# Second attention of a four-block transformer kernel: ranking laid out to end a slot sooner, the next tile's bias made two slots sooner

### Which function is being tuned?

```python
att = jnp.einsum('bhqd,bhkd->bhqk', q, k) * (1.0 / math.sqrt(hd))     # 16 heads of 64
att = jnp.where(causal[None, None], att, neg_inf)
S = jnp.maximum(att[:, 0], 0.0)                                       # head 0 alone
S = jnp.where(keepS[None], S, 0.0)
FF = jnp.cumsum(jnp.roll(S, 1, axis=-2).at[:, 0, :].set(0.0), axis=-2)
att = att - FF[:, None]
sorted_idx = jnp.argsort(jnp.where(causal[None], FF, jnp.inf), axis=-1)
...                                # keep = the 101 smallest of FF in each row, and the diagonal
att = jnp.where(keep[:, None], att, neg_inf)
y = jax.nn.softmax(att, axis=-1) @ v
```

### What was edited?

Two constants and the place of one call. `RANK_EARLY` goes from 2 to 3: the deadline of a tile's ranking moves from the sixth slot of the tile ahead (slot 5 of 0 to 7) to the fifth (slot 4), and all rankings are laid out again backwards from there, with the same costs and rooms. `PENALTY_AT` = 3: POOL makes the next tile's `adj` after it has scaled the probabilities of slot 3 of a tile, where it was slot 5.

```diff
             OUT_AFTER = 13
-            RANK_EARLY = 2
+            RANK_EARLY = 3
+            PENALTY_AT = 3
             RANK_COST = (0.33, 0.46, 0.6, 0.73)
             RANK_ROOM = (1.1, 1.45, 1.95, 2.6)
...
-                        if n % PAIRS == PAIRS - 1 - RANK_EARLY and n // PAIRS + 1 < TILES:
+                        if n % PAIRS == PENALTY_AT and n // PAIRS + 1 < TILES:
                             pool_penalty(pool, n // PAIRS + 1)
```

### What does the profiler show before the change?

The page is one execution under the profiler, slowest core; times in us unless marked ns, Lnnn a source line. Parts: engine busy times, 40 slices in busy tenths (PEclk is TensorE's granted clock), DMA queues, the critical chain, the costliest instruction groups (busy, mean ns, idle before and its releaser), DMA issues. The chain is left out here.

```text
span 1020.0 us, 19335 instructions
## 1 busy us (share of the span) xinstructions
PE 913.1 (90%) x6140; PEld 606.8 (59%) x6140; DVE 734.7 (72%) x2087; ACT 643.6 (63%) x1433; POOL 536.6 (53%) x664
## 2 busy tenths in 40 slices
PE   7999989899999999989999999989998998963297
PEld 5444444444678888866556666656665755552297
DVE  6467777773889999877987978797887789444022
ACT  2456556654678888845867677767777766741175
POOL 4143726343704345102667867786768768941444
PEclk9689999985999999999999999999999978985599
DMA  4000001000443434130000000000000000001883
GB/s 137 1 1 1 22 2 44 1 23 2 125 140 117 132 111 105 40 120 1 2 1 2 1 2 2 2 1 2 2 1 2 2 1 1 2 1 47 280 295 101
DMA packets 31131, 47.73 MB, mean 47 GB/s; under 512 B 3805, under 2 KB 18674, under 8 KB 30913
## 3 DMA queue, kind: packets, MB, share of 16 engines
q1 hardware_dynamic: 29104, 43.42, 14.2%
q0 software_dynamic: 1504, 3.17, 0.8%
q10 hardware_dynamic: 432, 0.01, 0.0%
HBM read 40.25 MB, written 6.79 MB: 46 GB/s over the span
## 5 line engine op out<-in xcount | busy, mean ns | idle before, releaser
L1506 POOL TENSOR_SCALAR probs<-probs,rinv 128x128 f32<-128x128 f32 (+3 forms) x256 | 273.7, 1084 | 109.7 <-DVE rinv L1371 109.7
L1365 DVE CUSTOM_DVE_ANT_0 probs<-psum,adj 128x128 f32<-128x128 f32 (+3 forms) x256 | 122.2, 478 | 58.4 <-PE psum L1226 42.6
L1441 ACT ACTIVATE probs<-probs,rowmin 128x128 f32<-128x128 f32 (+3 forms) x256 | 141.7, 560 | 27.4 <-DVE rowmin L1365 26.2
L1450 ACT ACTIVATE pt<-psum 128x128 f32<-128x128 f32 (+3 forms) x256 | 98.4, 435 | 76.5 <-PE psum L1236 74.4
L841 ACT ACTIVATE pT<-psum 128x1024 f32<-128x1024 f32 (+3 forms) x128 | 89.6, 702 | 67.1 <-PE psum L597 66.1
L1226 PE MATMUL psum<-k_sb,q_sb 64*128 64x256 f32 (+3 forms) x512 | 112.9, 494 | 18.4 <-DVE rowmin L1365 17.8
L769 DVE TENSOR_REDUCE top<-psum 128x2 f32<-128x256 f32 (+3 forms) x128 | 102.7, 818 | 23.7 <-PE psum L577 23.4
L1354 DVE MAX8 top<-w 128x8 f32<-128x131 f32 (+3 forms) x208 | 103.2, 496 | 4.6
L1236 PEld LDWEIGHTS psum<-ident,probs 128*128 128x128 f32 x640 | 68.7, 142 | 59.6 <-POOL probs L1506 33.5
L1814 ACT ACTIVATE r_hid<-psum,b1t 128x512 f32<-128x512 f32 x125 | 82.6, 689 | 30.7 <-PE psum L1653 26.8
L900 POOL TENSOR_SCALAR_AFFINE_SELECT pT<-pT 128x512 f32<-128x512 f32 x64 | 40.9, 639 | 115.0 <-ACT pT L841 114.9
(11 more groups left out here) (306 smaller groups left out, 1886.2 us busy)
## 6 DMA issues: line engine op xcount, KB each, us to landing
r_share<-shares SPq DMA_DIRECT2D x12, 1024.0 KB, 7.1
s_wb<-in_w_all SPq DMA_DIRECT2D x23, 514.5 KB, 5.5
sorted_x<-blank SPq DMA_DIRECT2D x1, 2967.0 KB, 11.4
s_xg<-sorted_x SPq DMA_DIRECT2D x23, 129.0 KB, 2.5
r_w1s<-in_w SPq DMA_DIRECT2D x16, 128.0 KB, 5.7
r_w2s<-in_w SPq DMA_DIRECT2D x16, 128.0 KB, 6.2
r_share<-shares SPq DMA_DIRECT2D x6, 256.0 KB, 3.5
r_share<-shares SPq DMA_DIRECT2D x2, 768.0 KB, 5.0
```

The source lines that it names most:

```text
L1365: dve.tensor_tensor_reduce(probs[:, k, 0:K], s_bank[h][:, 0:K], adj[:, OFF[i]:OFF[i] + K], 1.0, FLOOR, ALU.add, ALU.min, rowmin[:, k:k + 1 ...
L1441: act.activation(probs[:, k, 0:K], probs[:, k, 0:K], ACT.Exp, bias=rowmin[:, k:k + 1], scale=-1.0, accum_out=rsum[:, k:k + 1]).then_inc(ex ...
L1450: act.activation(pt[:, (2 * n + h) % 4, 0:K], t_bank[h][:, 0:K], ACT.Copy).then_inc(pt_ready, 1)
L1506: pool.tensor_scalar(probs[:, k, 0:K], probs[:, k, 0:K], rinv[:, k:k + 1], None, ALU.mult).then_inc(normed, 1)
```

### How fast was the old version?

| | before |
|---|---|
| time, median of 3 runs (lowest, highest) | 1015.03 us (1013.06, 1021.93) |
| profiled execution: time, span | 1021.81 us, 1020.0 us |
| PE, DVE, ACT, POOL busy over the span | 90%, 72%, 63%, 53% |
| from 471 to 900 us (second attention): PE, DVE, ACT, POOL busy, us of 429.00 | 407.54, 340.66, 306.47, 316.77 |
| batch by batch, PE busy | 105.95 of 114, 101.83 of 105, 101.84 of 105, 97.92 of 105 |
| batch by batch, DVE busy | 97.13, 85.47, 85.52, 72.54 |

### Faster or slower?

The kernel needs nearly the same time, 0.47% less.

| | before | after |
|---|---|---|
| time, median of 20 runs each (lowest, highest) | 1017.49 us (1010.01, 1022.89) | 1012.81 us (1007.07, 1017.01) |
| ratio, 95% interval | | 0.9953 [0.9936, 0.9970] |
| profiled span | 1020.0 us | 1014.7 us |
| second attention, from its first bias to its last | 423.79 us | 420.22 us |
| batch by batch | 115.39, 107.69, 107.68, 93.03 | 115.76, 107.48, 107.37, 89.61 |

What follows compares the result with a forecast made beforehand. TensorE was taken to bound the second attention; 3 us (last batch), 1.5 (first batch) and 1 (tile 3 starts) sum to 5.5 off 1015, so 1009.5 us, range 1004 to 1015.

Steps and rivals of the forecast that it cites:

- What bounds the stage: Second attention: TensorE bounds it, busy 407.5 of 429 us; at most about 18 us of waits for VectorE's bias can be won.
- Six waits end; each is worth less than half of itself to TensorE: Second attention: six bias waits for `adj`, 14.3 us of VectorE, all end and are worth some 6 us to TensorE.
- At the start of tile 3 in the first three batches next to nothing, 0 to 1 us each: Slot 24, first three batches: seven rankings instead of one, 2.2 us more, offset the sooner bias; gain 0 to 1 us each.
- The last batch, which ranks nothing there, keeps some 3 us: Last batch: no rankings at tile 3's start, so 5.6 us of ended waits give some 3 us of TensorE.
- The first batch gains 1 to 2 us, since rankings leave slots 5, 13 and 21 for slots with gaps: First batch: rankings move to earlier slots where VectorE sometimes waits for TensorE, gaining another 1 to 2 us.
- POOL's three operations delay the scaling by one slot at most, and the turn is three slots behind: POOL making `adj` earlier: three operations delay the scaling by at most one slot, with the turn three slots behind.
- The strongest way to the other side: Fuller slot 24 and ten operations in the first slot hold up scores, 2 us at four places: 1019 us; slower, chance 0.05.
- The sum: Whole kernel: 3 + 1.5 + 1 = 5.5 us off 1015, so 1009.5 us, within 1%.

### Why was the prediction right, and where one of its terms was wrong?

In what follows a slot is the work on two heads of one tile of 128 queries; a tile has eight slots, a batch four tiles, so slots 0 to 31, and tile i has 128(i+1) keys. `adj` is the bias that all heads of a tile share: VectorE ranks for it, in operations spread over earlier slots, and POOL makes it from the finished ranking. The decays are sums that TensorE makes for the next rankings and VectorE takes out of PSUM. A slot's length is taken from its first bias to that of the next slot.

The measured cause. The change gains because POOL makes each tile's `adj` two slots sooner, and because the ranking is done by then: all six waits of VectorE for `adj`, 14.3 us, are gone. Three quarters of that did not come out as time: the second attention is 3.6 us shorter (423.79 to 420.22), 3.4 of them in the last batch, and the kernel is 0.5% faster (ratio 0.9953, interval 0.9936 to 0.9970). Both halves are needed. With POOL's place moved alone the kernel took 1.0047 of the time before (the attention 6.6 us longer, 430.43 for 423.79 us), because POOL, in order, stood 25.7 us before rankings that were not done, and the scaling behind it kept TensorE waiting 9.7 us; after the two longest of these waits TensorE also ran at a lower clock, some 2.5 us each time. With the ranking laid out anew alone it took 1.0030 (3.0 us longer), because the waits for `adj` stayed, 13.5 us, and the new layout's own cost came on top.

- **What bounds the stage.** It was forecast that TensorE bounds it and that only its 17.8 us of waiting for VectorE's bias can be won. It held as a ceiling: no kernel of the study won more than 6.8 us (416.97 for 423.79). As an account of the last batch it did not hold throughout. These waits came to 17.2 us after the change and TensorE's idle time to 21.4 us for 21.5, although the attention is 3.6 us shorter. Around the three tile starts of the last batch (slots 7 and 8, 15 and 16, 23 and 24) TensorE's idle time did fall, from 5.6 to 1.9 us, and the six slots became 3.7 us shorter. But in slots 16 to 20 its instructions took 13.56 us at a granted clock of 0.79 before and 11.90 us at 1.00 after, and the five slots went only from 16.12 to 15.88 us: it is VectorE that is full there, busy for 15.6 and 15.5 us of them, and what TensorE gained in speed turned into idle time. So the total of the waits is no measure of the gain; the lengths of the slots are.
- **Six waits end; each is worth less than half of itself to TensorE.** Forecast from one place, where VectorE waited 2.67 us and TensorE only 1.06. At that place it held: the slot before the tile's start became 1.07 us shorter (3.77 to 2.70). It does not hold for all six: in the last batch the waits of 0.83, 1.24 and 3.58 us shortened their slots by 0.91, 1.33 and 1.49 us, so the two short ones counted in full.
- **At the start of tile 3 in the first three batches next to nothing, 0 to 1 us each.** It held, and for the reason that was given: slots 23 and 24 together became 0.79, 0.10 and 0.10 us shorter. In the second and third batches slot 24 has seven rankings where it had one; it grew by 0.97 us (2.70 to 3.67), which gives back nearly all of the 1.07 us of the slot before it. (The six rankings take 2.2 us of VectorE, but 1.11 us of that had been a wait for scores.) The second and third batches ended 0.21 and 0.31 us shorter. With six of the seven rankings put into slot 21 instead, behind the output projection, slot 24 was 2.70 us again and these batches were 1.2 us shorter than before (106.53 and 106.43 for 107.69 and 107.68 us); that shows the seven rankings to be the cost, and that slot 21 takes them for nothing.
- **The last batch, which ranks nothing there, keeps some 3 us.** It came out: 93.03 to 89.61 us, 3.4 us, nearly all the gain there is. The size is in part luck: at the ratio of 1.06 to 2.67, 5.6 us of waits would be worth 2.2 us, and the two short waits made up the rest. The last slots of its first three tiles went from 2.53, 3.47 and 4.68 to 1.62, 2.14 and 3.19 us, 3.7 us in all.
- **The first batch gains 1 to 2 us, since rankings leave slots 5, 13 and 21 for slots with gaps.** This step failed: it came out 0.37 us longer (115.39 to 115.76). Part was right: slot 13 shrank from 4.74 to 3.29 us. What left slot 21 gained nothing: slots 21 and 22 together take 6.80 us before and after. And the rankings that left slot 5 could go nowhere but into slot 0, the first there is, which now ranks ten times where it ranked six and grew from 3.93 to 5.73 us. VectorE did have a gap of 1.88 us behind that heap, in slot 1, where it waits for a decay from TensorE, and a gap of that kind is what the prediction counted on. The gap did not shrink: it is 1.88 us after the change as well, because what VectorE waits for was itself late. The ten rankings hold up VectorE's taking of an earlier decay out of its PSUM bank, TensorE's next fill (the projection of the keys) waits 1.14 us for that bank, and the decay behind it comes later by as much as VectorE does. With the first tile's ranking alone put back to its old deadline, in one execution, slot 0 was 3.93 us again and the first batch 114.33 us, 1.06 us less than before the change. Of these 1.06 us, 0.79 are the start of tile 3; slots 5 to 7 and 13, where rankings moved, gave only 0.75, and slots 27 to 31 took back 0.5. So even without the heap in slot 0 the term was too high, 0.75 us for 1 to 2.
- **POOL's three operations delay the scaling by one slot at most, and the turn is three slots behind.** True of the change, where TensorE's turns (the transposes of the scaled probabilities) lost 0.8 us to POOL in the attention, for 0.7 before. But it is true only because the ranking ends sooner: with POOL's place moved alone the scaling came so late that TensorE idled 2.56 us at one turn and 2.66 us at another.
- **The strongest way to the other side: the seven rankings in slot 24 and the ten in the first slot cost 2 us each.** Both costs are real, but 1.0 us in each of three batches and 1.8 us once, less than what the waits gave.
- **The sum.** Forecast 5.5 us off, measured 4.8 (interval 3.1 to 6.5); in the attention itself 3.6. The difference in the attention is the first batch, 0.37 us longer where 1.5 us were forecast to go. The traces give no credit for the whole time coming out nearer than that: its interval holds 3.6 as well, and the 1.7 us between the two profiled executions that lie outside the attention fall where the program is the same.

The Trainium skill, in the page "PSUM — Partial Sum Buffer", section "Engine vs sequencer instructions", says that "ScalarE/VectorE/GpSimdE queues are strict FIFO". The runs agree: with POOL's place moved alone, its 5.31 us in front of an unfinished ranking passed to the scaling behind it, and the delay of VectorE's ten rankings passed to the decay behind them.

One thing stays open. Within the last batch slots 4 and 5 of tile 1 took 7.26 us with the change and 5.92 us in the run with the first tile's old deadline, whose last batch has the same program; TensorE's granted clock is below 1.00 near there in both (0.86 over 25 us), and in the first of the two slots it was 0.50 with the change and 0.88 in that run. So a microsecond or so of the last batch moves with the clock from run to run, and its 3.4 us are no finer than that.

### What carries over to other kernels?

Where two engines are chained in program order, moving the consumer's work ahead pays only if the producer is moved with it; here each half alone made the kernel slower and both together made it faster. Work that is laid out sooner lands somewhere: find the slot it lands in, and ask whether the engine's next output there is one that the bounding engine waits for. Which engine sets the length can change within a stage, and where the clock of one of them moves, its busy and idle times move with it: compare the lengths of like slots. A gap in which an engine waits is not free room if what it waits for depends on that same engine's earlier work; a slot in which the bounding engine is busy with something long (here the output projection) is.

### What did the runs show of the hardware that was not expected?

The two slots of over 8 us with POOL's place moved alone were not foreseen: TensorE's idle time of 2.56 and 2.66 us before the turns was about what POOL's lateness explains, and the rest is the clock. The clock fell during the idle time: in the first of the two places it was 1.00 until 546.0 us, TensorE stood idle from 544.7 to 547.2 us, and from 547.24 us on it was 0.50. Over the stretches the means were 0.64 and 0.65, and four score matmuls of 64x512 took 2.08 us in both places instead of 1.13. So of the two levels, 2.4 and 1.2 GHz, it had fallen to the lower. The Trainium skill, in "TensorE: Matmul & The Clock Gate", section "What's actually happening", gives the same two levels for a busy and an idle array. The granted clock of this run, 1.00 and 0.50, agrees; the matmul times stand at a ratio of 1.84 (2.08 / 1.13).
